# Held adjacency loads, a moved search, paired roots, a filled tail, and slot matrices on ACT in a sparse graph-attention kernel

## Chip, cores and metric

One core of one Trainium2 chip. The metric is device time in microseconds. The kernel before: median of 3 runs 328.07 us (326.17 to 330.56). The profiled execution took 326.77 us, with a span of 325.0 us from the first to the last instruction.

## What is computed

```
h = relu(layernorm(x))                           # x: 4096 x 256
neib_att = tanh(neigh @ Wn1 + bn1) @ Wn2 + bn2   # 4096 x 32
value    = neigh @ Wv + bv                       # 4096 x 128
x_att    = tanh(h @ Wx1 + bx1) @ Wx2 + bx2
ws = leaky_relu(x_att @ neib_att.T, 0.01)
ws = softmax(where(adj > 0, ws, -9e15), axis=1)  # adj: 4096 x 4096 int32, about 4 ones in a row
out = x + concatenate([h @ Wfx + bfx, ws @ value], axis=1)
```

## The kernel before, in words

The 4096 rows are G = 8 groups of 512, each of R = 4 tiles of 128 rows. `adj` (64 MB) is read once, a tile of 2 MB at a time, into NA = 3 buffers. The score of a row is needed only where `adj` is 1, so the kernel finds the columns, gathers the neighbours' rows, and does a softmax over at most 16 of them.

Prologue. For each neighbour group PE makes value and tanh input (`wide_n`), VectorE adds the bias, ACT does the tanh and stores 512 rows of 160 floats into `table` in DRAM (`tanh_rows`, line 767, 8 stores on ACT's own DMA queue). GpSimd sums the values for an average row.

Per tile t: SP loads `adj` tile t (line 366, after `adj_read` of tile t-3). ACT turns it into bf16 bits (`read_adj`, line 753, 3 buffers `bits`). PE multiplies the eight 512-column pieces by powers of two and adds column codes in PSUM `psS` (`search`, lines 581 and 583, 2 banks). VectorE keeps the largest eight of each of four segments (`cells`, line 906).

Per group g: VectorE `rank` and `decode` turn these into up to 16 columns a row (`index`, `pkx`, `extra`). The first J = 3 neighbours of each row are "own", gathered straight from `table` by 12 indirect DMAs on GpSimd (line 451). The rarer others are packed into 2 x 128 slots a tile: `place_extra` (PE, line 594), `extra_places` (VectorE, lines 969 to 979, makes the 0/1 matrices `pick`), `pick_extra` (PE, line 604), `extra_index` (VectorE: copy of the result to `got`, line 987, then `slot` and `xindex`), and 8 more gathers (line 458). `extra_rows` (line 1007) makes the transposed matrices `pickT`, one in the two table tiles `taball`. Then `own_scores` (VectorE), `spread_scores` (PE, line 614), `softmax_in`, the exponential (ACT, line 799), `softmax_out`, `own_sum` (12 multiply-adds, line 1075), `give_back` (PE, line 622), `weigh_extra` (lines 1081 to 1086), `mix` (PE, line 632), `result` (line 1093), store (SP, line 377).
The dense half of group g: `moments` (VectorE), `rstds` (GpSimd, lines 443 and 445, a power of -1/2), `shifts` (line 886), `normalise` (ACT, line 781), `turn_x` (PE), `copy_T` (ACT), `wide_x` (PE), `left_half` (VectorE, line 893), `tanh_hid`, `turn_tx`, `copy_txT`, `make_q`, `keep_q`.

Order. Each engine has its program written out by hand: an iteration i, from -1 to 7, does the dense half and searches of group f = i + 2, the picking of group i + 1 and softmax and sum of group i. All waits are semaphores; an engine that waits holds back everything behind it. GpSimd runs `gather(0)` to `gather(7)` in order, each own first, then others (in group 7 the others lie between the two halves of the own). The gathers fill NCB = 3 buffers; `gather(g)` needs `mix(g - 3)`. At the end a check over all rows decides whether a slow dense path runs; with this input it does not. A program prints the functions that are touched:

## Time and profile before

| what | value |
|---|---|
| median of 3 runs | 328.07 us (326.17 to 330.56) |
| profiled execution | 326.77 us, span 325.0 us |
| busy: PE / VectorE (DVE) / ACT / GpSimd (POOL) | 72% / 67% / 46% / 62% of the span |
| mean granted clock of TensorE | 0.77 of full speed |
| DMA | 93.81 MB, mean 289 GB/s |
| chain that ended last | POOL 22%, DMA 21%, PE 19%, DVE 18%, issue 10%, ACT 6% |

A busy share is a mean over stages with different limits: the slices of the profile show DMA at 7 to 9 tenths up to about 245 us and little after it, ACT with nothing from 270 us on, and PE's granted clock at 5 tenths in five of the last six. What ends a wait in each stage is read from the timelines. In a timeline row stand start, duration, engine, line, operation, output and inputs, shapes, count, and in brackets how long the engine sat idle before and what released it.

### The profile page before, as it was taken

To read this page: it belongs to the slowest core of one execution; us is meant where nothing else is said; L and a number is where in the kernel's file an instruction comes from. 1 tells how busy PE (TensorE), PEld (TensorE's weight loads), DVE (VectorE), ACT (ScalarE), POOL (GpSimd) and SP (SyncE) were. 2 spreads that over 40 slices of the span, in tenths; PEclk is the share of its full clock that TensorE was granted. 3 is DMA by queue.
4 is the path that set the end of the run, shared out by engine and by line. 5 is a ranking of instruction groups with operands and counts; after the bars stand their busy time and mean duration, and the time that the engine had idled before them with its cause. 6 is when DMAs were issued, how large, how long until landed. Compare 5 with 4: busy or idle time off the path is not lost.

```text
span 325.0 us, 4033 instructions
## 1 busy us (share of the span) xinstructions
PE 233.5 (72%) x1182; PEld 171.2 (53%) x1198; DVE 218.8 (67%) x911; ACT 149.2 (46%) x137; POOL 200.5 (62%) x210
## 2 busy tenths in 40 slices
PE   3996806356986986898679879866986892846262
PEld 3993501114646663775457476636654681845262
DVE  3346341705888798789679987984988788683260
ACT  1138218285965486377527654862696310000000
POOL 6464014560678784887678577878777776877300
PEclk9999565959697699679858966995799587557555
DMA  7999996959999999999999899899887213113101
GB/s 276 408 404 420 429 414 234 422 205 383 359 401 413 389 350 389 377 364 376 364 322 376 330 357 346 317 374 374 290 313 269 62 41 99 48 35 112 35 0 70
DMA packets 17433, 93.81 MB, mean 289 GB/s; under 512 B 4480, under 2 KB 6942, under 8 KB 13312
## 3 DMA queue, kind: packets, MB, share of 16 engines
q1 hardware_dynamic: 7632, 77.84, 61.2%
q0 software_dynamic: 7712, 10.69, 10.8%
q10 hardware_dynamic: 2064, 4.99, 3.9%
q8 instruction: 10, 0.16, 0.2%
q14 instruction: 15, 0.12, 0.1%
HBM read 89.12 MB, written 6.82 MB: 295 GB/s over the span
## 4 chain that ended last, share of the span: by engine, by line
POOL 22%; DMA 21%; PE 19%; DVE 18%; issue 10%; ACT 6%; SPq 1%; POOLq 1%; ACTq 0%; DVEq 0%
POOL colsall L451 12%; POOL colsall L458 9%; DMA colsall<-table,xindex 8%; DMA table<-bitsall 7%; PE psS L583 6%; DMA adjt<-adj 6%; ACT bitsall L753 5%; PE psO L614 4%; PE psO L622 2%; DVE xall L1075 2%; PE psO L632 2%; PE psW L555 2%; DVE cand L906 2%; PE psS L581 1%; DVE cand L928 1%
## 5 line engine op out<-in xcount | busy, mean ns | idle before, releaser
L451 POOL DMA_INDIRECT colsall<-table,index x96 | 103.8, 1081 | 43.9 <-issue 33.3
L753 ACT ACTIVATE bitsall<-adjt 128x4096 bf16<-128x4096 int32 x32 | 115.4, 3605 | 15.9 <-DMA table<-bitsall 13.5
L458 POOL DMA_INDIRECT colsall<-table,xindex x64 | 70.0, 1093 | 29.4 <-issue 19.2
L583 PE MATMUL psS<-bitsall,bitdiag 128*128 128x512 bf16 x240 | 73.0, 457 | 3.0 <-issue 3.0
L583 PEld LDWEIGHTS psS<-bitsall,bitdiag 128*128 128x128 bf16 x256 | 25.9, 112 | 42.4 <-issue 27.3
L906 DVE MAX8 cand<-psS 128x8 f32<-128x128 f32 x128 | 28.2, 283 | 19.0 <-PE psS L583 18.6
L799 ACT ACTIVATE prob<-leak 128x64 f32<-128x64 f32 x8 | 2.0, 256 | 74.3 <-DVE leak L1054 74.3
L581 PE MATMUL psS<-colcode,ones 1*128 1x512 f16 x32 | 14.9, 466 | 26.8 <-ACT bitsall L753 26.8
L604 PE MATMUL psE<-pk,pick 128*128 128x47 f32 x128 | 21.0, 342 | 16.4 <-DVE pick L979 16.4
L604 PEld LDWEIGHTS psE<-pk,pick 128*128 128x128 f32 x128 | 19.8, 243 | 18.1 <-DVE pick L979 18.1
L1075 DVE SCALAR_TENSOR_TENSOR xall<-colsall,pnorm,xall 128x128 f32<-128x128 f32 x96 | 25.9, 347 | 0.0
L622 PE MATMUL psO<-pnorm,pick 128*128 128x13 f32 x128 | 18.3, 283 | 9.3 <-DVE pnorm L1063 9.3
L555 PEld LDWEIGHTS psW<-wide_all,rowsT 128*128 128x128 f32 x128 | 23.4, 235 | 2.4 <-issue 1.7
L555 PE MATMUL psW<-wide_all,rowsT 128*128 128x160 f32 x128 | 24.5, 346 | 0.0
L622 PEld LDWEIGHTS psO<-pnorm,pick 128*128 128x128 f32 x128 | 18.3, 226 | 9.5 <-DVE pnorm L1063 9.5
L781 ACT ACTIVATE hgrp<-xall,shift,rstd 128x256 f32<-128x256 f32 x32 | 16.6, 588 | 14.2 <-DVE shift L886 13.7
L581 PEld LDWEIGHTS psS<-colcode,ones 1*128 1x128 f16 x32 | 3.0, 93 | 33.7 <-ACT bitsall L753 31.3
L763 ACT ACTIVATE rowsT<-psT 128x1024 f32<-128x1024 f32 x8 | 8.2, 1021 | 23.8 <-PE psT L528 23.8
L614 PE MATMUL psO<-spread,pickT 128*128 128x13 f32 x64 | 14.3, 369 | 6.0 <-DVE spread L1034 6.0
L614 PEld LDWEIGHTS psO<-spread,pickT 128*128 128x128 f32 x64 | 14.0, 331 | 6.4 <-DVE spread L1034 6.4
L614 PE MATMUL psO<-spread,taball 128*128 128x13 f32 x64 | 14.3, 368 | 4.0 <-DVE spread L1034 4.0
L614 PEld LDWEIGHTS psO<-spread,taball 128*128 128x128 f32 x64 | 13.9, 330 | 4.5 <-DVE spread L1034 4.5
(146 smaller groups left out, 355.0 us busy)
## 6 DMA issues: line engine op xcount, KB each, us to landing
adjt<-adj SPq DMA_DIRECT2D x32, 2048.0 KB, 10.4
xall<-x SPq DMA_DIRECT2D x8, 512.0 KB, 11.8
out<-xall SPq DMA_DIRECT2D x8, 512.0 KB
colsall<-neighT ACTq DMA_DIRECT2D x4, 512.0 KB, 7.9
colsall<-neighT SPq DMA_DIRECT2D x4, 512.0 KB, 9.5
colsall<-table,index POOLq DMA_INDIRECT x96
colsall<-table,xindex POOLq DMA_INDIRECT x64
table<-bitsall ACTq DMA_DIRECT2D x3, 320.0 KB, 21.9
```

The costliest lines, as they stand in the source:

```text
L451: nc.gpsimd.indirect_dma_start(cols[b][:, r, j, :], None, table[:, :], bass.IndirectOffsetOnAxis(ap=index[g % 2][:, r, j:j + 1], axis=0), ...
L458: nc.gpsimd.indirect_dma_start(cols[b][:, e // CH, J + e % CH, :], None, table[:, :], bass.IndirectOffsetOnAxis(ap=xindex[:, e:e + 1], axi ...
L555: last = nc.tensor.matmul(psW[:, o:o + TW], rowsT[g % 2][:, k, r * P:(r + 1) * P], wide_w["x"][:, k, :], start=False, stop=r % 2 == 1 and ...
L581: nc.tensor.matmul(psS[b][:], ones16[:], colcode[:], start=True, stop=False)
L583: last = nc.tensor.matmul(psS[b][:], bitdiag[:, k, :], bits[c][:, k * CELL:(k + 1) * CELL], start=False, stop=k == NK - 1)
L604: last = nc.tensor.matmul(psPick[:, e, :], pick[g % 2][:, r, c * P:(c + 1) * P], pk[:, R * g + r, 0:PKW], start=True, stop=True)
L614: last = nc.tensor.matmul(psSpread[:, e // CH, :], pickT[g % 2][:, e, :], spread[:, e, :], start=e % CH == 0, stop=e % CH == CH - 1)
L622: last = nc.tensor.matmul(psBack[:, e, :], pick[g % 2][:, r, c * P:(c + 1) * P], pnorm[:, r, J:RANKS], start=True, stop=True)
L753: nc.scalar.activation(bits[t % NB], adjt[t % NA][:], ACT.Relu, accum_out=adjsum[:, t:t + 1]).then_inc(adj_read, 1)
L781: nc.scalar.activation(hgrp[:, r, :], xall[:, t, :], ACT.Relu, scale=rstd[:, t:t + 1], bias=shift[:, t:t + 1]).then_inc(h_ready, 1)
L906: nc.vector.max(cand[:, r, 8 * s:8 * s + 8], psS[t % 2][:, s * w:(s + 1) * w]).then_inc(cells_kept, 1)
L1075: nc.vector.scalar_tensor_tensor(xr, cols[b][:, r, j, 0:DO], pnorm[:, r, j:j + 1], xr, ALU.mult, ALU.add).then_inc(own_added, 1)
```

## The change

It has these parts.
- SP: `adj` loads from tile 2 on, and the x tiles of groups 1 and 2, wait until table store 5 has landed; x tiles are loaded a group earlier afterwards. The wait for the output stores moves behind the check's branch.
- PE: one of the two searches at the end of an iteration moves into the next, between `turn_x(f)` and `pick_extra(i + 1)`. At the end 24 matmuls whose results nobody reads (`keep_warm`) fill PE's waits, and the check's matmul moves up.
- GpSimd: roots for two groups in one call, five calls instead of eight.
- VectorE gives up two operations to ACT: the copy of the picked entries to `got`, and the matrices `pickT`, which ACT makes as relu(1 - (row number - wanted)^2), with the sign of the wanted number turned.
- ACT: `read_adj(4)` moves ahead of `copy_txT(0)`; `keep_picked` and `extra_rows` stand ahead of the exponentials.
- VectorE: `shifts(1)` behind `extra_places(0)`, `moments` one group earlier, the last of three own sums of group 7 behind `weigh_extra`, the flag ahead of the last products.

```diff
@@ gpsimd and tables
+    ROOTS = [(0, 1), (1, 3), (3, 5), (5, 7), (7, 8)]
+    ROOTS_BY = [next(n for n, (g0, g1) in enumerate(ROOTS) if g0 <= g < g1) + 1 for g in range(G)]
-            def rstds(g):
-                pool.wait_ge(var_ready, R * (g + 1))
-                nc.gpsimd.tensor_scalar(vareps[:, tiles(g)], meanvar[:, tiles(g), 1], EPS, None, ALU.add).then_inc(vareps_ready, 1)
-                pool.wait_ge(vareps_ready, g + 1)
-                nc.gpsimd.tensor_tensor(rstd[:, tiles(g)], vareps[:, tiles(g)], halfneg[:], ALU.pow).then_inc(rstd_ready, 1)
+            def roots(n):
+                g0, g1 = ROOTS[n]
+                ts = groups(g0, g1)
+                pool.wait_ge(var_ready, R * g1)
+                nc.gpsimd.tensor_scalar(vareps[:, ts], meanvar[:, ts, 1], EPS, None, ALU.add).then_inc(vareps_ready, 1)
+                pool.wait_ge(vareps_ready, n + 1)
+                nc.gpsimd.tensor_tensor(rstd[:, ts], vareps[:, ts], halfneg[:, 0:R * (g1 - g0)], ALU.pow).then_inc(rstd_ready, 1)
-                        if r == 2 and g + 2 < G:
-                            rstds(g + 2)
+                        if r == 2 and g in (0, 1, 3, 5):
+                            roots((0, 1, 3, 5).index(g) + 1)
@@ sync
             load_adj(0)
             load_adj(1)
+            sp.wait_ge(table_stored[5], 16)
+            load_adj(2)
             load_x(1)
-            load_adj(2)
+            load_adj(3)
             load_x(2)
-            load_adj(3)
             for t in range(NA + 1, NT):
                 load_adj(t)
-                if t % R == 1 and t // R + 2 < G:
-                    load_x(t // R + 2)
+                if t in (R, R + 1):
+                    load_x(t - 1)
+                if t % R == 1 and t >= 2 * R and t // R + 3 < G:
+                    load_x(t // R + 3)
...
-            sp.wait_ge(out_stored, 16 * G)
...
+            sp.wait_ge(out_stored, 16 * G)
@@ tensor
+            def check():
+                pe.wait_ge(check_step, 6)
+                nc.tensor.matmul(psCheck, onesf[:], badsum[:], start=True, stop=True).then_inc(check_sum, 1)
+
+            def keep_warm(n):
+                pe.wait_ge(cells_kept, SEG * NT)
+                for k in range(n):
+                    nc.tensor.matmul(psS[0][:], bitdiag[:, k % NK, :], bits[(NT - 1) % NB][:, 0:CELL], start=True, stop=True)
             search(R)
-            search(R + 1)
             for i in range(-1, G):
...
                 if exists(f):
                     turn_x(f)
+                    search(R * f + 1)
                 if exists(i + 1):
                     pick_extra(i + 1)
                 if exists(i):
                     spread_scores(i)
+                if i == G - 1:
+                    check()
+                    keep_warm(10)
+                    pe.wait_ge(prod_ready, G)
+                    keep_warm(8)
...
                 if exists(i):
                     give_back(i)
+                if i == G - 1:
+                    keep_warm(6)
...
                 if exists(f + 1):
                     search(R * (f + 1))
-                    search(R * (f + 1) + 1)
@@ scalar
+            def keep_picked(g):
+                act.wait_ge(picked, g + 1)
+                if g >= 2:
+                    act.wait_ge(prodx_ready, g - 1)
+                nc.scalar.activation(got[g % 2][:], psPick, ACT.Copy).then_inc(got_ready, 1)
+
+            def extra_rows(g):
+                b = g % 2
+                act.wait_ge(got_ready, g + 1)
+                if g >= 2:
+                    act.wait_ge(mixed, g - 1)
...
+                for e in range(E):
+                    nc.scalar.activation(pickT[b][:, e, :], rowno[:], ACT.Square, bias=got[b][:, e, PKR:PKR + 1]).then_inc(away_from, 1)
+                act.wait_ge(away_from, E * (g + 1))
+                nc.scalar.activation(pickT[b], pickT[b], ACT.Relu, bias=1.0, scale=-1.0).then_inc(pickT_ready, 1)
             tanh_hid(0)
+            read_adj(R)
             copy_txT(0)
             normalise(1)
-            read_adj(R)
             read_adj(R + 1)
...
                     read_adj(R * f + 2)
+                if exists(i + 1):
+                    keep_picked(i + 1)
+                    extra_rows(i + 1)
                 if exists(i):
                     exponentials(i)
@@ vector
-                nc.vector.tensor_copy(got[b][:], psPick).then_inc(got_ready, 1)
...
-                nc.vector.tensor_tensor(pickT[b], rowno[:].unsqueeze(1).to_broadcast([P, E, P]),
-                                        got[b][:, :, PKR:PKR + 1].to_broadcast([P, E, P]), ALU.is_equal).then_inc(pickT_ready, 1)
...
                 if g == G - 1:
+                    dve.wait_ge(check_sum, 1)
+                    nc.vector.tensor_scalar(flag[:], psCheck[0:1, :], 0.0, None, ALU.is_gt).then_inc(flag_ready, 1)
                     own_products(g)
                     sum_own()
...
-            shifts(1)
             for i in range(-1, G):
                 if exists(i + 1):
                     keep_q(i + 1)
                     extra_places(i + 1)
+                if i == -1:
+                    shifts(1)
...
-                if exists(i + 1):
-                    extra_rows(i + 1)
                 if exists(i):
-                    own_sum(i)
+                    own_sum(i, range(J if i < G - 1 else J - 1))
...
                     weigh_extra(i)
-                if exists(i + 4):
-                    moments(i + 4)
+                if i == G - 1:
+                    own_sum(i, [J - 1])
+                if i == -1:
+                    moments(3)
+                if exists(i + 5):
+                    moments(i + 5)
```

On PE, around the first pick: `psS` is a search, 128x4 into `psE` is `place_extra(0)`, `psT<-ident,hgrp` is `turn_x(1)`, `psE<-pk,pick` is `pick_extra(0)`. Before:

```order
27 L566 MATMUL psT<-qw,txT 128x132
28 L581 MATMUL psS<-colcode,ones 128x512
29 L583 MATMUL psS<-bitsall,bitdiag 128x512 x8
30 L581 MATMUL psS<-colcode,ones 128x512
31 L583 MATMUL psS<-bitsall,bitdiag 128x512 x8
32 L594 MATMUL psE<-extra,before 128x4
33 L528 MATMUL psT<-ident,hgrp 128x128 x8
34 L604 MATMUL psE<-pk,pick 128x47 x8
```

and now:

```order
27 L576 MATMUL psT<-qw,txT 128x132
28 L591 MATMUL psS<-colcode,ones 128x512
29 L593 MATMUL psS<-bitsall,bitdiag 128x512 x8
30 L604 MATMUL psE<-extra,before 128x4
31 L538 MATMUL psT<-ident,hgrp 128x128 x8
32 L591 MATMUL psS<-colcode,ones 128x512
33 L593 MATMUL psS<-bitsall,bitdiag 128x512 x8
34 L614 MATMUL psE<-pk,pick 128x47 x8
```

The second search now stands behind `turn_x(1)`, between it and the pick; the same holds in every later iteration that has one.

On ACT, one iteration in the middle (`hgrp` is `normalise`, `tx` and `txT` the hidden half, `rowsT` is `copy_T`, `prob` the exponential). Before:

```order
44 L788 ACTIVATE tx<-psW 128x128
45 L795 ACTIVATE txT<-psT 128x128
46 L753 ACTIVATE bitsall,adjsum<-adjt 128x4096
47 L763 ACTIVATE rowsT<-psT 128x1024
48 L753 ACTIVATE bitsall,adjsum<-adjt 128x4096
49 L799 ACTIVATE prob<-leak 128x64
50 L753 ACTIVATE bitsall,adjsum<-adjt 128x4096
```

and now:

```order
54 L776 ACTIVATE bitsall,adjsum<-adjt 128x4096
55 L786 ACTIVATE rowsT<-psT 128x1024
56 L776 ACTIVATE bitsall,adjsum<-adjt 128x4096
57 L824 ACTIVATE got<-psE 128x376
58 L836 ACTIVATE pickT<-rowno,got 128x128 x8
59 L838 ACTIVATE pickT<-pickT 128x1024
60 L842 ACTIVATE prob<-leak 128x64
61 L776 ACTIVATE bitsall,adjsum<-adjt 128x4096
```

Ten instructions for the next group's slots now stand between the `adj` read and the exponential.

On PE, the last iteration (`psO<-spread` is `spread_scores(7)`, `psO<-pnorm` is `give_back(7)`, `psO<-colsall` is `mix(7)`). Before:

```order
177 L614 MATMUL psO<-spread,taball 128x13 x8
178 L622 MATMUL psO<-pnorm,pick 128x13 x8
179 L632 MATMUL psO<-colsall,taball 128x128 x8
180 L687 MATMUL psE<-badsum,onesf 128x1
181 L690 TENSOR_LOAD flag
```

and now:

```order
177 L624 MATMUL psO<-spread,taball 128x13 x8
178 L648 MATMUL psE<-badsum,onesf 128x1
179 L654 MATMUL psS<-bitsall,bitdiag 128x512 x18
180 L632 MATMUL psO<-pnorm,pick 128x13 x8
181 L654 MATMUL psS<-bitsall,bitdiag 128x512 x6
182 L642 MATMUL psO<-colsall,taball 128x128 x8
```

The check's matmul moved ahead, and 18 and 6 matmuls without a reader stand before `give_back(7)` and `mix(7)`.

## Rows read from the trace of the kernel before

**Rows 1.** Who waited for whom, on GpSimd: us in total, times, longest.
```profile
POOL colsall L451 <- DVE index L962: 10.6, 5, 3.4
```
**Rows 2.** DMA queues from 27 to 49 us (q1 SP, q10 ACT): packets, MB, share.
```profile
q1 hardware_dynamic: 727, 7.36, 78.8%
q10 hardware_dynamic: 865, 1.97, 22.6%
```
**Rows 3.** The line of the `adj` loads: landing times of its 32 issues.
```profile
DMA to landing us min/median/max: 7.6/10.4/31.1
```
**Rows 4.** Timeline of GpSimd: first gather, first "others", first own of group 7.
```profile
52.41 1.18 POOL L451 DMA_INDIRECT colsall<-table,index  x1 [6.49 <-issue]
...
82.38 1.00 POOL L458 DMA_INDIRECT colsall<-table,xindex  x1 [10.20 <-DVE xindex L998]
...
275.38 1.07 POOL L451 DMA_INDIRECT colsall<-table,index  x1 [2.32 <-DVE index L962]
```
**Rows 5.** Timelines of ACT, PE and VectorE in the start.
```profile
47.86 3.62 ACT L753 ACTIVATE bitsall<-adjt 128x4096 bf16<-128x4096 int32 x1 [13.45 <-DMA table<-bitsall]
...
63.04 2.07 ACT L781 ACTIVATE hgrp<-xall,shift,rstd 128x256 f32<-128x256 f32 x4 [4.18 <-DVE shift L886]
...
69.30 3.59 PE L583 MATMUL psS<-bitsall,bitdiag 128*128 128x512 bf16 x8
...
73.36 2.18 PE L583 MATMUL psS<-bitsall,bitdiag 128*128 128x512 bf16 x8
...
75.61 0.17 DVE L969 COPY pk<-psE 128x4 f32<-128x4 f32 x1 [12.40 <-PE psE L594]
...
78.38 1.98 PE L604 MATMUL psE<-pk,pick 128*128 128x47 f32 x16 [1.91 <-DVE pick L979]
```
**Rows 6.** Timelines of GpSimd, VectorE and PE, one turn of the two-group loop.
```profile
153.54 0.99 POOL L458 DMA_INDIRECT colsall<-table,xindex  x1 [0.30 <-issue]
...
162.28 0.43 DVE L1022 TENSOR_TENSOR prodx<-colsall,got 128x256 f32<-128x256 f32 x1 [2.68 <-DMA colsall<-table,xindex]
...
163.86 3.59 PE L614 MATMUL psO<-spread,pickT 128*128 128x13 f32 x16 [2.60 <-DVE spread L1034]
...
174.56 1.85 PE L622 MATMUL psO<-pnorm,pick 128*128 128x13 f32 x16
...
178.40 1.98 PE L632 MATMUL psO<-colsall,pickT 128*128 128x128 f32 x16
...
187.01 0.99 POOL L451 DMA_INDIRECT colsall<-table,index  x1 [2.56 <-DVE index L962]
...
214.52 0.99 POOL L458 DMA_INDIRECT colsall<-table,xindex  x1 [0.30 <-issue]
```
**Rows 7.** VectorE: timeline row of the compare; its waits for `place_extra`.
```profile
230.02 1.22 DVE L1007 TENSOR_TENSOR taball<-rowno,got 128x1024 f32<-128x1024 f16 x1
...
DVE pk L969 <- PE psE L594: 17.5, 7, 12.4
```
**Rows 8.** ACT's groups by shape (busy us, mean ns, idle before); the root's line.
```profile
L781 ACT ACTIVATE hgrp<-xall,shift,rstd 128x256 f32<-128x256 f32 x32 | 16.6, 588 | 14.2 <-DVE shift L886 13.7 <-ACT taball L767 0.5
L763 ACT ACTIVATE rowsT<-psT 128x1024 f32<-128x1024 f32 x8 | 8.2, 1021 | 23.8 <-PE psT L528 23.8
...
L799 ACT ACTIVATE prob<-leak 128x64 f32<-128x64 f32 x8 | 2.0, 256 | 74.3 <-DVE leak L1054 74.3
...
L445 POOL TENSOR_TENSOR rstd<-vareps,halfneg x8: 1044/1045/1053, 23.3 to 224.1; 128x4 f32<-128x4 f32 x8
```
**Rows 9.** The last matmuls on PE; SP's wait for the last store.
```profile
309.58 3.59 PE L622 MATMUL psO<-pnorm,pick 128*128 128x13 f32 x16 [6.95 <-DVE pnorm L1063]
...
315.09 3.79 PE L632 MATMUL psO<-colsall,taball 128*128 128x128 f32 x16 [1.91 <-DVE colsall L1086]
...
SPq L397 <- DMA out<-xall: 2.7, 1, 2.7
```

33 lines of the change are left out of this document (13 added, 20 removed).

## The prediction

> **What bounds the kernel now.** I read the chain of work that ended last, then who waited for whom on GpSimd, and then the timelines around the places they name. GpSimd (POOL) issues 20 indirect gathers for each group of 512 rows, 12 "own" (line 451) and 8 "others" (line 458), each of about 1.0 us with 0.3 us of issue behind it, so 26 us a group. From the first "others" at 82.4 us, for which it waited 10.2 us, it hardly stops: what is left is 10.6 us in five waits for `index` [rows 1, 4]. So three stretches matter. **Start**, to 82.4 us: the first gather issues at 52.4, yet the second kind only at 82.4. **Middle**, some 30 us a group (the own gathers of groups 4 and 7 start at 187.0 and 275.4, 29.5 each [rows 4, 6]): one loop is GpSimd alone, the other is two groups long. The last "others" of a group issues at 153.5; VectorE starts on its data at 162.3 (8.7 us of landing); the `index` that comes at the end of that VectorE iteration lets GpSimd go on at 187.0 (24.7 us); it then needs 27.5 us to the last "others" of that group at 214.5 [rows 6]. The sum is 61.0 us, against 2 x 26 plus two root calls and some stretched gathers for GpSimd alone: the two loops are within some 2 us of each other. **Tail**, from the last gather: a serial chain of PE and VectorE in which PE runs at half clock.
>
> **Start, part by part.** The hold: `adj` load 2 and what follows waits until table store 5 has landed. Between 27 and 49 us the SP queue moved 7.36 MB and the ACT queue with the stores 1.97 MB, in 727 and 865 packets: the engines alternate packets, and an adjacency packet is the larger one [rows 2]. Together that is 0.424 MB a us. Alone, the 1.97 MB take 4.6 us, so store 5 lands at about 32.5 and all of them by 34; before, ACT waited 13.5 us for them, to 47.9 [rows 5]. The Trainium skill (DMA: Bandwidth & Descriptors, Queues, rings and completion order) says that an engine serves its queue rows in turn, a packet at a time; the nearly equal packet counts agree. Load 2 then lands 7.6 us after its issue, the shortest landing of the trace [rows 3], at 40, so that ACT reads it 7.5 us earlier than at 47.9 [rows 5]. Behind it stand 2.1 MB each 4.9 us and the x tiles 1.2 us each: load 3 lands at 46.5, 4 at 52.8, 5 at 59. The first gather comes when `index` is there, at 42 instead of 52.4 [rows 4].
>
> But that gain is off the path. What "others" of group 0 waits for is, in the new order: read 4 (3.6 us) done at 56.7; `copy_txT`, `make_q` to 58.3; search 4 at low clock, 0.3 + 3.6 [rows 5], to 62.2; places and pick matrices on VectorE, 2.7 us (75.6 to 78.4 [rows 5]), to 64.9; only now `shifts(1)`, which the change puts behind them; `normalise(1)` 2.1 us [rows 5] to 67.1; read 5 to 70.8; search 5 to 75.0, since it now stands ahead of the pick; the pick, 2.0 us at the high clock as at 78.4 [rows 5] and up to 3.6, to 77.8; from the pick's end to the gather 2.0 us as from 80.4 to 82.4, and 0.4 for the hand-over to ACT: 80.3. Before, 82.4 [rows 4]. **Start: -2.0 us** (bounds: -5 if both searches and the pick run at high clock; +8 in the rival below).
>
> **Middle.** Removed from VectorE: the `pickT` compare, 1.22 us, and the copy of `got` [rows 7]. The compare stands between `pnorm` and the sums; PE meanwhile needs 12.55 us from the first `spread` matmul at 163.86 to the end of `give_back` at 176.41 [rows 6], and VectorE waits for it before `weigh_extra`. So where PE sets the path the 1.22 us bring nothing; I count nothing. If PE were quicker, it would be up to 1.0 a group. Added to ACT, where the shapes are not in the trace. Copy of 376 columns: between 0.26 and 1.02, take 0.5. Eight Squares of 128x128 with one operand pointer: not below 0.2 each (0.26 is one of 64 columns on its own, and those in a row overlap), not above 0.52 (normalise: four of 256 columns with two pointers in 2.07 us); take 0.3, since half the columns and one pointer lie nearer to the first: 2.4. Relu on 1024 columns 1.0 [rows 5, 8]. With gaps 4.2 us a group, bounds 3.1 to 6. The Trainium skill (ScalarE: Activation LUTs, on the cost of an ACTIVATE) adds about 93 ns for a pointer operand, which would give 0.29 each and 2.3 in sum. ACT sits idle 74.3 us ahead of the eight exponentials [rows 8], which hides it; but the exponential now stands behind it. Both follow the pick: the spread matmuls (3.6 us) and five small VectorE instructions (1.3) take 4.9 us, ACT's 4.2, so it is just in time. Without that cover it costs what it overhangs, less the search and `wide_x` that PE does between spread and `give_back` anyway.
>
> Moving one search behind `turn_x` lets `place_extra` go as soon as `extra` is there. VectorE waited for it 17.5 us, 12.4 of them at the start [rows 5, 7]: 5.1 over six iterations, 0.85 each, of which some 0.2 stay. It helps only iterations that wait for no landing. Root calls: a pair costs 1.05 us [rows 8] and a small add ahead of it, 1.3 in all on GpSimd. From "others" of group 0 on, five calls become three; those inside groups 2 and 4 vanish. Two of the three take 8 columns instead of 4: the same at best, twice at worst, 1.0 us. Following the even groups, whose loop is landing, VectorE, gathers: -2.0 at the start, +0.8 in iteration 0 where read 9 and its search now stand ahead of pick and spread, -1.3 in group 2, -1.3 in group 4 gives -3.8 when group 6 is gathered; iteration 5 may add up to 0.8 from the place wait; own gathers of group 7: -4.2. **Middle: -2.2 us**, bounds +1 and -7.
>
> The `sp` order later (x tiles one group sooner, moments too) uses time that was there: no read of `adj` waited for a landing after the first.
>
> **Tail.** Before: last `give_back` 3.6 us, `weigh_extra` 1.8, last mix 3.8, at low clock [rows 9]; at high clock 1.85 and 1.98 [rows 6]. The new idle matmuls, 10 ahead of the last products and 8 behind, run 0.45 us each at the low clock, as those of a search (8 in 3.59): from 302.7 that is nearly gap-free work to where `pnorm` comes. Of two searches in a row the first ran its eight in 3.59 us and the second, from 4.6 us on, in 2.18 [rows 5]; so here the clock has risen by 308.6 or so (times before the shift), and the last ones may hold PE 0.3 us. Four of the 12 sums move under the mix; the other 8 (2.2 us) end 0.3 us behind `give_back`. New chain: 309.6, +2.2, +1.85, +2.0 = 315.6 instead of 318.9: -3.3, less 0.3. **-3.0**, bounds -3.5 and +1.3 (clock stays low: 18 and 6 idle matmuls last longer than the waits they fill). The Trainium skill (TensorE: Matmul & The Clock Gate, HAM oscillation) holds PE gaps to be what loses the clock; the rows of the tail, low after waits of 7 and 2 us [rows 9], agree. The flag and the branch go under the last store, whose wait of 2.7 us [rows 9] moves behind them: **-0.8**, of 2 us between landing and end.
>
> **Sum.** The profiled execution took 326.8 us (span 325.0). 326.8 - 2.0 - 2.2 - 3.0 - 0.8 = 318.8. The median of the three runs, 328.1, is 1.3 higher than that execution, and half a run's scatter above the lowest, 326.2; I say 319.
>
> **Rivals.** (A) as summed, 315 to 322.5; chance 0.47.
> (B) PE stays at the high clock. The search in front of the pick shortens the gap ahead of it, and spread and the next search, 3.6 and 4.1 us, would need about half. Then VectorE's own path binds, from which the 1.22 us compare is gone, about 1 us a group for seven: 312. For it: the moved search. Against: the spread ran at the low clock at 163.9 [rows 6] behind a wait for a landing, and that wait stays. 0.18.
> (C) The middle gains nothing: reads and gathers closer together make landings longer than 8.7 us, or ACT's 4.2 us overhang the exponential. The page's DMA row shows them busy 8 to 9 tenths there already. 326.8 - 2.0 - 3.8 = 321.0, and with 0.6 us a group over five groups 324. 0.20.
> (D) The hold costs more than it frees, and the kernel is slower. Everything from load 2 on hangs on store 5: each us that it lands after 32.5 goes one for one into reads 2 to 5 and the first `xindex`. Break-even is at 40.5; at 44 the time is 318.8 + 11.5 = 330.3. For it: nothing in the trace shows stores alone. Against: at equal packets they cannot be slower than before, and without the large ones each turn is short. 0.15, of which 0.03 over 2% slower.
>
> **Chances.** Faster by over 2% (about what a measurement of this kernel can tell) is below 321.5: 0.43 of A, all of B, 0.04 of C: 0.65. Slower by over 2% is above 334.6: 0.03. Same 0.32. Range 311 to 326: it leaves out about 0.06 of B below and 0.11 of D above, and takes in C with its overhang and -7 in the middle down to 311. A alone: 315 to 322.5.
>
> **What would show it.** Start: read 2 at 40 to 41, first gather near 42, "others" of group 0 near 80.3 with a POOL wait for `xindex` near 10 us still. Middle: own gathers of group 7 near 271; no 1.1 us waits on `pk` line 969; ACT exponentials behind slot matrices with little or no idle time in some groups; 8-column root between 1.0 and 2.1 us. Tail: last `give_back` and mix near 1.9 and 2.0 us, granted clock high at the end. Wrong would be a first "others" outside 77 to 84, or a spread matmul group below 2.5 us in most groups (then B).

## The result, and the profile after

| what | before | changed |
|---|---|---|
| median | 328.19 us (326.17 to 330.56, 4 runs) | 313.6 us (313.4 to 316.0, 4 runs) |
| profiled execution | 326.77 us, span 325.0 us | 313.63 us, span 311.9 us |
| ratio | | 0.957, 95% interval 0.9491 to 0.9649 |

The changed kernel is faster, by 14.6 us or 4.4%. The forecast was 319, with a range of 311 to 326, and 0.65 for faster by over 2%; the time lies inside the range and below its middle. The same kernel, timed again in another group of runs (below), took 315.86 us, ratio 0.9643 (0.9589 to 0.9697), which is nearer to the forecast, so part of the distance is scatter. Five executions that took over 1.5% longer than the fastest of the same kernel are left out of the medians below (322.64 and the profiled 327.11 us without idle matmuls, 317.03 and 318.97 us of the warm start, 330.11 us of the kernel before in the third group), and of the profile at 327.11 us no time of the middle is compared.

The page of the kernel after, its first part and its slices (tenths busy, granted TensorE clock in tenths, DMA):

```profile
span 311.9 us, 4153 instructions
PE 237.9 (76%) x1206; PEld 167.2 (54%) x1222; DVE 207.3 (66%) x895; ACT 180.5 (58%) x217; POOL 195.9 (63%) x204
PEclk9999697757979598789958956895799669555589
DMA  7999999999999999799999989898999313321402
```

ACT's share went from 46% to 58%, since it has the slot matrices now; VectorE lost 11.5 us of work. PEclk ends with 8 and 9, where five of the last six slices were at 5 before: the idle matmuls at work. Timeline of GpSimd, in the columns of [rows 4]: the first gather, the first root call for two groups, the first "others", the own gathers of groups 2 and 7:

```profile
43.19 1.12 POOL L462 DMA_INDIRECT colsall<-table,index  x1 [11.67 <-DVE index L1008]
57.62 1.68 POOL L456 TENSOR_TENSOR rstd<-vareps,halfneg 128x8 f32<-128x8 f32 x1
77.77 0.99 POOL L469 DMA_INDIRECT colsall<-table,xindex  x1 [10.27 <-DVE xindex L1042]
121.86 1.00 POOL L462 DMA_INDIRECT colsall<-table,index  x1 [4.71 <-DVE index L1008]
...
269.53 1.00 POOL L462 DMA_INDIRECT colsall<-table,index  x1 [0.31 <-issue]
```

Against [rows 4], the first gather comes 9.2 us earlier, but the first "others" only 4.6 us; GpSimd waits 10.3 us for `xindex` as it did before. From there on:

| us | before | changed | gain so far | forecast |
|---|---|---|---|---|
| first "others" | 82.38 | 77.77 | 4.6 | 2.0 |
| own gathers of group 7 | 275.38 | 269.53 | 5.9 | 4.2 |
| last gather | 303.40 | 295.51 | 7.9 | 4.2 |
| last `result` starts | 318.91 | 307.71 | 11.2 | 7.2 |
| end of span | 325.0 | 311.9 | 13.1 | 8.0 |

So of the 5.1 us by which the sum fell short, 2.6 came in the start, 2.0 between the first own gather of group 7 and the last one, 0.3 in the tail, 1.1 behind the start of the last `result`, and the middle proper gave 1.0 less than forecast.

ACT in the start (the reads of `adj` tiles 2, 3 and 4, `normalise(1)`, then the new copy, the eight Squares and the Relu), and one exponential in the middle:

```profile
39.45 3.62 ACT L776 ACTIVATE bitsall<-adjt 128x4096 bf16<-128x4096 int32 x1 [4.20 <-DMA adjt<-adj]
45.61 3.62 ACT L776 ACTIVATE bitsall<-adjt 128x4096 bf16<-128x4096 int32 x1 [2.45 <-DMA adjt<-adj]
52.54 3.62 ACT L776 ACTIVATE bitsall<-adjt 128x4096 bf16<-128x4096 int32 x1 [3.06 <-DMA adjt<-adj]
64.14 2.07 ACT L804 ACTIVATE hgrp<-xall,shift,rstd 128x256 f32<-128x256 f32 x4 [7.73 <-DVE shift L932]
75.85 0.48 ACT L824 ACTIVATE got<-psE 128x376 f32<-128x376 f32 x1 [1.53 <-PE psE L614]
76.37 2.44 ACT L836 ACTIVATE pickT<-rowno,got 128x128 f32<-128x128 f16 x8
78.84 1.06 ACT L838 ACTIVATE pickT<-pickT 128x1024 f32<-128x1024 f32 x1
...
134.13 0.24 ACT L842 ACTIVATE prob<-leak 128x64 f32<-128x64 f32 x1
```

The reads no longer wait for the table stores (13.45 us in [rows 5]) but for their own loads, 4.2 us and less. The new work is 0.48 + 2.44 + 1.06 = 4.0 us a group; at 134.13 the exponential stands directly behind the Relu, with no idle time between. Lines of the waits view (us in total, times, longest):

```profile
ACT prob L842 <- DVE leak L1090: 28.1, 5, 20.5
PE psE L604 <- DVE extra L1005: 13.0, 6, 4.3
DVE prodx L1056 <- DMA colsall<-table,xindex: 8.3, 3, 3.8
DVE pk L1015 <- PE psE L604: 5.8, 2, 3.3
```

ACT's idle time ahead of the exponentials fell from 74.3 us in [rows 8] to 28.1, and VectorE's waits for `place_extra` from 17.5 us to 5.8 [rows 7]; now it is PE that waits there, for `extra`. The tail on PE (`spread`, the check, the first 18 idle matmuls, of which the trace has 17, `give_back`, 6 idle ones, `mix`) and the last `result`:

```profile
292.54 3.59 PE L624 MATMUL psO<-spread,taball 128*128 128x13 f32 x16 [2.38 <-DVE spread L1068]
296.78 5.12 PE L654 MATMUL psS<-bitsall,bitdiag 128*128 128x512 bf16 x17 [0.24 <-issue]
301.74 1.89 PE L632 MATMUL psO<-pnorm,pick 128*128 128x13 f32 x16
303.48 1.46 PE L654 MATMUL psS<-bitsall,bitdiag 128*128 128x512 bf16 x6
305.62 2.05 PE L642 MATMUL psO<-colsall,taball 128*128 128x128 f32 x16 [0.69 <-DVE colsall L1122]
307.71 0.69 DVE L1129 TENSOR_TENSOR xall<-psO,xall 128x512 f32<-128x512 f32 x1 [1.09 <-PE psO L642]
```

Against [rows 9], `give_back` takes 1.89 us instead of 3.59 and `mix` 2.05 instead of 3.79.

### The profile page after: what moved, and what is told of

Same layout as the page of the kernel before. It is cut to its first block, busy times and chain, and to the rows that moved or that the text cites. A ratio compares the mean times of both kernels' runs of the same rounds, so it can differ in the third digit from the quotient of the medians.

```text
span 311.9 us, 4153 instructions
## 1 busy us (share of the span) xinstructions
PE 237.9 (76%) x1206; PEld 167.2 (54%) x1222; DVE 207.3 (66%) x895; ACT 180.5 (58%) x217; POOL 195.9 (63%) x204
## 4 chain that ended last, share of the span: by engine, by line
PE 27%; POOL 21%; DMA 17%; DVE 14%; issue 11%; ACT 7%; SPq 1%; POOLq 0%; ACTq 0%; DVEq 0%
POOL colsall L462 12%; DMA adjt<-adj 12%; PE psS L593 11%; POOL colsall L469 8%; ACT bitsall L776 4%; PE psW L565 3%; PE psO L624 3%; DMA colsall<-table,xindex 3%; PE psO L632 2%; PE psE L614 2%; DMA table<-bitsall 2%; PE psO L642 2%; PE psS L591 2%; PE psT L538 1%; DVE cand L974 1%
## 5 line engine op out<-in xcount | busy, mean ns | idle before, releaser
L593 PE MATMUL psS<-bitsall,bitdiag 128*128 128x512 bf16 x241 | 81.7, 494 | 2.4 <-issue 1.3
L804 ACT ACTIVATE hgrp<-xall,shift,rstd 128x256 f32<-128x256 f32 x32 | 16.6, 588 | 12.0 <-DVE shift L932 11.5
L565 PEld LDWEIGHTS psW<-wide_all,rowsT 128*128 128x128 f32 x128 | 21.5, 218 | 2.4 <-issue 1.9
L565 PE MATMUL psW<-wide_all,rowsT 128*128 128x160 f32 x128 | 22.3, 325 | 0.0
L614 PE MATMUL psE<-pk,pick 128*128 128x47 f32 x128 | 18.3, 316 | 3.0 <-DVE pick L1025 3.0
L632 PE MATMUL psO<-pnorm,pick 128*128 128x13 f32 x128 | 16.6, 269 | 2.4 <-DVE pnorm L1099 2.4
L842 ACT ACTIVATE prob<-leak 128x64 f32<-128x64 f32 x8 | 2.0, 252 | 28.2 <-DVE leak L1090 28.1
L538 PE MATMUL psT<-ident,hgrp 128*128 128x128 f32 x64 | 12.1, 351 | 7.5 <-ACT hgrp L804 5.6
L624 PE MATMUL psO<-spread,taball 128*128 128x13 f32 x64 | 12.0, 330 | 6.4 <-DVE spread L1068 6.4
L1033 DVE SCALAR_TENSOR_TENSOR slot<-got,colid,negslot 128x104 f32<-128x104 f32 x8 | 2.6, 323 | 20.9 <-ACT got L824 20.9
L548 PE MATMUL psW<-wide_all,colsall 128*128 128x160 f32 x64 | 11.4, 341 | 5.1 <-DMA colsall<-neighT 5.1
L624 PEld LDWEIGHTS psO<-spread,taball 128*128 128x128 f32 x64 | 11.6, 280 | 6.9 <-DVE spread L1068 6.9
```

Of the source, the lines that this page charges most:

```text
L565: last = nc.tensor.matmul(psW[:, o:o + TW], rowsT[g % 2][:, k, r * P:(r + 1) * P], wide_w["x"][:, k, :], start=False, stop=r % 2 == 1 and ...
L593: last = nc.tensor.matmul(psS[b][:], bitdiag[:, k, :], bits[c][:, k * CELL:(k + 1) * CELL], start=False, stop=k == NK - 1)
L614: last = nc.tensor.matmul(psPick[:, e, :], pick[g % 2][:, r, c * P:(c + 1) * P], pk[:, R * g + r, 0:PKW], start=True, stop=True)
L624: last = nc.tensor.matmul(psSpread[:, e // CH, :], pickT[g % 2][:, e, :], spread[:, e, :], start=e % CH == 0, stop=e % CH == CH - 1)
L632: last = nc.tensor.matmul(psBack[:, e, :], pick[g % 2][:, r, c * P:(c + 1) * P], pnorm[:, r, J:RANKS], start=True, stop=True)
L804: nc.scalar.activation(hgrp[:, r, :], xall[:, t, :], ACT.Relu, scale=rstd[:, t:t + 1], bias=shift[:, t:t + 1]).then_inc(h_ready, 1)
```

## Experiments

Twelve kernels ran in three groups; the kernels of a group ran on one chip beside the kernel before (327.64, 327.56 and 327.42 us there). The last three columns are starts in the profile, in us: the first gather of "others", the first own gather of group 7, the last `result`.

| kernel | median us (runs) | ratio, 95% interval | first "others" | own, group 7 | last result |
|---|---|---|---|---|---|
| changed, first | 313.6 (4) | 0.957, 0.9491 to 0.9649 | 77.77 | 269.53 | 307.71 |
| changed, again | 315.86 (6) | 0.9643, 0.9589 to 0.9697 | 80.24 | 270.36 | 310.12 |
| before + hold | 323.84 (9) | 0.9898, 0.9863 to 0.9933 | 76.95 | 273.15 | 316.14 |
| changed, no hold | 316.88 (4) | 0.9698, 0.9639 to 0.9756 | 79.70 | 268.80 | 307.59 |
| searches back | 317.36 (4) | 0.9705, 0.9642 to 0.9768 | 77.61 | 270.48 | 311.36 |
| slots on VectorE | 317.67 (4) | 0.9701, 0.9639 to 0.9762 | 80.71 | 272.84 | 312.54 |
| single roots | 317.95 (4) | 0.9745, 0.9676 to 0.9814 | 77.62 | 272.57 | 311.37 |
| no idle matmuls | 319.14 (3) | 0.9732, 0.9666 to 0.9797 | 79.55 | | |
| store wait first | 316.65 (4) | 0.9657, 0.9596 to 0.9718 | 80.11 | 272.30 | 310.23 |
| shift early | 314.82 (4) | 0.9603, 0.9529 to 0.9677 | 75.78 | 267.87 | 308.93 |
| warm start | 313.64 (4) | 0.9595, 0.9529 to 0.9661 | 78.06 | 269.65 | 307.37 |
| early and warm | 317.48 (6) | 0.9686, 0.9631 to 0.9742 | 73.40 | 272.87 | 312.96 |
| warm middle | 314.65 (6) | 0.9615, 0.956 to 0.9669 | 78.80 | 268.88 | 308.84 |

The ten runs of the changed kernel together have a median of 315.5 us (312.89 to 317.08); a difference below some 2 us between rows of this table is not resolved.

**The hold.** Taken out of the changed kernel, and put alone into the kernel before:

```diff
             load_adj(1)
-            sp.wait_ge(table_stored[5], 16)
             load_adj(2)
```

> The changed kernel without the wait of the load queue for table store 5; all else stays. Theory (the hold brings reads 2 to 5 forward, but the first xindex by less, since the places, shifts(1), normalise(1) and search 5 follow each other after read 4): read 2 near 47, first gather near 51, first 'others' at 81 to 82 instead of 77.8, time 313.6 + 3.7 = about 317. Rival (all of the 8 us that read 2 moves reach the end): first 'others' at 85 to 86, time about 321.5. Rival (the hold is hidden behind the later waits): 313.6 within 1 us.

> The kernel before with the hold alone (load 2 waits for table store 5, load order as in the change). Theory: index of group 0's second part comes at 57, as in the changed kernel, so shifts(1) at 57.4 instead of 62.8; normalise, reads 4 and 5, both searches follow; first 'others' at 76.5 to 77.5 instead of 82.4, time 328.1 - 5 = about 323. Rival (the hold needs the moved search and read 4 to be worth anything): first 'others' above 80, time 326 or more.

Alone it is worth 1.0% (0.9898), that is 3.8 us, and its first "others" stands at 76.95, 5.4 us earlier than before. Taken out, the first "others" moves by only 1.9 us, to 79.70. ACT and PE in that kernel:

```profile
47.74 3.62 ACT L775 ACTIVATE bitsall<-adjt 128x4096 bf16<-128x4096 int32 x1 [12.18 <-DMA table<-bitsall]
51.35 3.60 ACT L775 ACTIVATE bitsall<-adjt 128x4096 bf16<-128x4096 int32 x1
55.11 3.60 ACT L775 ACTIVATE bitsall<-adjt 128x4096 bf16<-128x4096 int32 x1
65.59 2.07 ACT L803 ACTIVATE hgrp<-xall,shift,rstd 128x256 f32<-128x256 f32 x4 [6.62 <-DVE shift L931]
...
75.24 2.50 PE L613 MATMUL psE<-pk,pick 128*128 128x47 f32 x16
```

Read 2 starts 8.3 us later than with the hold (47.74 against 39.45), but reads 3 and 4 then follow without a gap, because their loads landed while ACT waited for the stores. Read 4 starts at 55.11 against 52.54, 2.6 us later, and `normalise(1)` 1.45 us later. Of the first gather's 10 us, 1.45 us are left where it counts, and 0.5 us more is the clock of the pick, 2.50 us against 2.03. Against the second profile of the changed kernel even less is left: `normalise(1)` starts at 65.16 there and the first "others" at 80.24, 0.5 us behind the kernel without the hold. In the kernel before, read 4 started at 65.02, because it stood behind `normalise(1)`; the hold alone brings it to 59.95, its place in ACT's program alone (the kernel without the hold) to 55.11, and both to 52.54. The two parts mostly take the same gain. In the time, 316.88 against 315.5 is not resolved, so what the hold is worth inside the change stays open; only alone it is shown.

**The searches.** Both at the end of an iteration again, as before:

```diff
                     turn_x(f)
-                    search(R * f + 1)
 ...
                     search(R * (f + 1))
+                    search(R * (f + 1) + 1)
```

with `shifts(1)` ahead of the loop, as there.

> The changed kernel with the two searches back at the end of each iteration, ahead of the places; shifts(1) must then stand ahead of the loop, or the engines would wait for each other in a ring. Compare with e8_shift_early, which has the same early shift. Theory: place_extra waits for the second search again, about 1.1 us in most iterations, and VectorE's wait on line 1015 comes back; but PE has no wait in front of turn_x and keeps the high clock through turn_x and pick. First 'others' near 75.5, middle from own gathers of group 2 to group 7 at 148 to 150; time 312 to 315. Rival (the moved search is what shortens the middle): 3 us or more slower than e8_shift_early in the middle alone.

VectorE waits 16.6 us for `place_extra` again, 9.8 of them in the start (5.8 us in the changed kernel), and GpSimd waits 9.56 us for group 2's `index` at 125.74, against 4.71 at 121.86. Against the first profile of the changed kernel it is 1.0 us behind at group 7 and 3.7 us at the last result, against the second 0.1 and 1.2. From the first "others" to group 7 it needs 192.9 us, the kernel with the early shift 192.1, so the rival of 3 us in the middle is not borne out. With 317.36 us, outside the 312 to 315 expected, the kernel is 1.9 us above the ten runs, at the edge of what is resolved.

**Slot matrices on VectorE.** The copy and the compare of before are put back:

```diff
-                    keep_picked(i + 1)
-                    extra_rows(i + 1)
@@ vector
+                nc.vector.tensor_copy(got[b][:], psPick).then_inc(got_ready, 1)
+                if exists(i + 1):
+                    extra_rows(i + 1)
```

> The changed kernel with the copy of the picked entries and the compare that makes the slot matrices back on VectorE, where they stood; ACT is rid of 10 instructions a group. Theory (PE sets the path between the spread matmuls and give_back, so the 1.22 us compare is covered, and the copy stands in a wait): first 'others' within 0.5 us of 77.8, own gathers of group 7 within 1.5 us of 269.5, time 313.6 to 315. Rival (VectorE is the bound of the middle): 1.8 us a group in seven groups, own gathers of group 7 at 278 or later, time about 324.

Its median is 2.2 us above the ten runs and outside what was expected. Between the first "others" and group 7 it needs 192.1 us; the changed kernel needed 191.8 and 190.1, and 192.2 in the kernel of the store wait, which is the same up to its last instructions. The rival's 278 at group 7 did not come (272.84). So the profile shows no cost of VectorE's 1.22 us beyond the scatter, and the intervals of the ratios overlap: unresolved, at most some 2 us.

**Single roots.** Eight calls of 4 columns again:

```diff
-    ROOTS = [(0, 1), (1, 3), (3, 5), (5, 7), (7, 8)]
+    ROOTS = [(g, g + 1) for g in range(G)]
```

> The changed kernel with a root call for each group, placed as before the change (group 1 ahead of the gathers, then one in each of gathers 0 to 5). From the first 'others' on that is five calls of 1.6 us on GpSimd instead of two of 2.3 (8 columns took 1.67 to 1.77 instead of 1.04) and one of 1.6: 1.8 us more. Theory (GpSimd waits for the index in three or four of the groups, so most of it falls into those waits): own gathers of group 7 later by 0 to 1 us, time 313.6 to 315. Rival (GpSimd's own work is the bound): 1.8 to 2.6 us later, time 316. First 'others' unchanged.

The start is the same (77.62), and group 7's own gathers start at 272.57: 195.0 us from the first "others", 2.8 to 4.8 us more than in the three profiles with the same middle as the changed kernel. The ratio, 0.9745, has an interval that touches the changed kernel's second one only from 0.9676 to 0.9697. The calls themselves explain only part of it: five of 1.3 us against three, two of which take 0.6 to 0.7 us longer for eight columns (1.67 to 1.77 us against 1.04), make 1.2 us. The rest came as longer waits for landings, 5.23 and 5.81 us in two groups; but the kernel with the store wait first has waits of 3.92 and 7.13 us in the same groups and needs 192.2 us, so no run parts that from scatter. That work taken from GpSimd counts is likely by these rows, and not shown.

**The tail.** Without the 24 idle matmuls:

```diff
-                    keep_warm(10)
-                    pe.wait_ge(prod_ready, G)
-                    keep_warm(8)
 ...
-                    keep_warm(6)
```

> The changed kernel without the 24 matmuls that nobody reads. Theory (they hold PE's clock through the last group): the last give_back takes 3.6 us instead of 1.9 and the last mix 3.8 instead of 2.0, of which weigh_extra starts 1.5 to 1.7 later and the result 3.3 later; nothing changes ahead of the last spread; time 316.9. Rival (the split own sum is what shortened the tail): less than 1 us slower.

Its last matmuls:

```profile
310.74 3.59 PE L632 MATMUL psO<-pnorm,pick 128*128 128x13 f32 x16 [6.08 <-DVE pnorm L1094]
316.24 3.78 PE L642 MATMUL psO<-colsall,taball 128*128 128x128 f32 x16 [1.91 <-DVE colsall L1117]
```

They are the times of [rows 9] again, and from the last gather to the last result it takes 15.5 us, as before, against 12.2 with them: 3.3 us. The split own sum and the moved check are still in this kernel, so they alone shorten nothing. The median is 3.6 us above the ten runs.

**The wait for the output.** Ahead of the check's branch again:

```diff
+            sp.wait_ge(out_stored, 16 * G)
             sp.wait_ge(flag_ready, 1)
```

> The changed kernel with the load queue's wait for the output stores back ahead of the check's branch. Theory (load of the flag and branch, about 1 us, now lie under the landing of the last store): end of the span 0.8 to 1.9 us later after the last result, which took 3.5 us to the end of the span in the changed kernel and 5.4 before the change. Rival: the 1.9 us come from the flag's place on VectorE and not from the wait, then no change. Either is at the edge of what the median can tell; the profile decides.

From the start of the last `result` to the end of the span it takes 5.4 us; in the changed kernel, with the wait behind the branch, 4.2, and before 6.1. So the order of the waits is worth 1.2 us of the 1.9 gained, by one profile; the 0.7 left belong to what else moved there (the check's matmul, the flag), and no run parted them. Ten of the eleven profiles with the wait behind the branch have 4.1 to 4.2 us there, but the one without idle matmuls has 5.2, since SP waited 2.8 us for its last store and not 1.8: a landing can move this term by 1 us.

**The start again.** `shifts(1)` ahead of `extra_places(0)`:

```diff
                     keep_q(i + 1)
+                    if i == -1:
+                        shifts(1)
                     extra_places(i + 1)
```

> The changed kernel with one line moved: shifts(1) on VectorE ahead of extra_places(0) instead of behind it. In the changed kernel VectorE is idle for 3.3 us there and normalise(1) waits 7.7 us for this shift. Theory: shift at 59.5 instead of 64.0, normalise, turn_x, read 5, search 5 and pick move by about 4.5 as far as load 5 has landed (issued about 49, so by 61); first 'others' at 73.5 to 75 instead of 77.8, time 313.6 - 3 = about 310.5. Rival (load 5 or the clock of PE holds it): first 'others' within 1 us of 77.8, same time.

`normalise(1)` starts at 60.70 instead of 64.14, 3.4 us earlier, and search 5 begins at 66.43 instead of 69.87; but the pick takes 3.48 us instead of 2.03, and the first "others" gains 2.0 us. At the last result nothing is left against this profile (308.93 against 307.71), and the median, 314.82, is far from the 310.5 expected. Against the second profile of the changed kernel, whose pick was as slow, it is 4.5 us earlier at the first "others", 2.5 at group 7 and 1.2 at the last result. This led to the last group of runs: is it the clock at the pick that makes the start scatter, and does a better start bring anything?

> The changed kernel once more, to have it on the same chip as the three beside it, and to see how much one program scatters in the start. Theory: 313 to 316 us. The first pick on TensorE runs at a clock that differs from run to run of one program (2.03, 2.50 and 3.48 us in three programs that are the same up to there), so the first others start anywhere in 77.6 to 80.1 us and the time moves by up to 2.3 us with it. Rival (the start is fixed by the program, and the 77.8 us of the first profile is its true value): 77.8 again, pick 2.0 us.

The changed kernel again, PE and GpSimd at the first pick, and the same of the first profile behind it:

```profile
71.42 3.59 PE L593 MATMUL psS<-bitsall,bitdiag 128*128 128x512 bf16 x8
74.81 3.49 PE L614 MATMUL psE<-pk,pick 128*128 128x47 f32 x16
80.24 1.00 POOL L469 DMA_INDIRECT colsall<-table,xindex  x1 [12.11 <-DVE xindex L1042]
```

```profile
73.79 2.03 PE L614 MATMUL psE<-pk,pick 128*128 128x47 f32 x16
```

One and the same program: the pick took 2.03 us at the high level of the clock in one profile and 3.49 at the low level in the other, and the first "others" starts at 77.77 or at 80.24. Of these 2.5 us the pick is 1.5; it also started 1.0 us later, 0.5 of that because search 4 took 3.59 us and not 3.06. Two more kernels have this start unchanged: with the store wait first the pick took 3.48 us ("others" at 80.11), without the idle matmuls of the tail 2.35 (79.55). (The 2.50 us that the expectation names is the kernel without the hold, which is not the same up to there.) The forecast had 80.3 with a pick of about 2.8. The rival, a start fixed by the program, is out.

Idle matmuls in the first iteration, which change no result, each 512 columns on an unused bank:

```diff
+                    if i == -1:
+                        idle(1, 10)
                     turn_x(f)
+                    if i == -1:
+                        idle(1, 3)
                     search(R * f + 1)
```

> The changed kernel with 13 idle matmuls of 512 columns in iteration -1: 10 between place_extra(0) and turn_x(1), where TensorE waited 5.15 us, and 3 between turn_x(1) and search 5, where it waited 1.6 us. Theory (those gaps are what drops the clock ahead of the first pick): search 5 takes 2.2 us or less instead of 3.6, the pick 1.9 to 2.0 us always, first others at 76.2 to 76.8 us instead of 77.8 to 80.1, and the time 1.5 to 2.5 us below that of the changed kernel beside it. Rival (the idle matmuls are at the low clock, 0.45 us each, and hold up turn_x or the search; the clock rises only behind them): search 5 still 3.6 us, no gain, at most 1 us lost. Second rival: the start gains 1.5 us and the middle eats it, as a landing or GpSimd itself binds: same time.

```profile
61.35 2.32 PE L652 MATMUL psS<-bitdiag 128*128 128x512 bf16 x10
66.54 1.09 PE L538 MATMUL psT<-ident,hgrp 128*128 128x128 f32 x8 [2.88 <-ACT hgrp L813]
67.47 1.40 PE L652 MATMUL psS<-bitdiag 128*128 128x512 bf16 x3
70.14 0.60 PE L591 MATMUL psS<-colcode,ones 1*128 1x512 f16 x1 [1.27 <-ACT bitsall L785]
70.68 3.59 PE L593 MATMUL psS<-bitsall,bitdiag 128*128 128x512 bf16 x8
74.07 2.03 PE L614 MATMUL psE<-pk,pick 128*128 128x47 f32 x16
```

My theory failed here: search 5 still took 3.59 us. The clock was still high at 61.35, so the ten took 0.23 us each and not the 0.45 that I had sized them by; they ended 2.9 us before `turn_x`. That still took 1.09 us, but the three behind it took 0.47 each, and search 5, behind a gap of 1.3 us, was all at the low level. The same start ran again in the last kernel below: there search 5 took 2.62 us and the pick 3.49, so the pick of 2.03 us here is not the idle matmuls' doing. The median, 313.64, is within scatter of the changed kernel.

With `shifts(1)` early as well, the gaps are short enough to be filled (5 idle matmuls ahead of `turn_x(1)`, 6 behind it):

> shifts(1) ahead of extra_places(0), and 5 idle matmuls ahead of turn_x(1) and 6 behind it. With the shift early the gap ahead of turn_x is near 2 us and that behind it near 2.5 us, and in the run without idle matmuls the pick ran at the low clock, 3.48 us, first others at 75.8 us, time as the changed kernel. Theory (it was the clock that took back the early shift's gain): pick 2.0 us, search 5 2.2 us, first others near 74, and 311 to 313 us, about 2 us below the changed kernel. Rival (the start is no longer what counts: the middle takes back what it gains, as group 7's own gathers came at 267.9 with the early shift against 269.5, yet the end was the same): first others near 74 but the time within 1 us of the changed kernel.

```profile
66.30 1.90 PE L593 MATMUL psS<-bitsall,bitdiag 128*128 128x512 bf16 x8
68.04 1.88 PE L614 MATMUL psE<-pk,pick 128*128 128x47 f32 x16
...
73.40 0.99 POOL L469 DMA_INDIRECT colsall<-table,xindex  x1 [5.30 <-DVE xindex L1051]
...
177.50 1.00 POOL L469 DMA_INDIRECT colsall<-table,xindex  x1 [0.30 <-issue]
190.92 0.49 DVE L1065 TENSOR_TENSOR prodx<-colsall,got 128x256 f32<-128x256 f32 x1 [10.27 <-DMA colsall<-table,xindex]
214.49 1.07 POOL L462 DMA_INDIRECT colsall<-table,index  x1 [8.87 <-DVE index L1017]
```

Now the clock does what was wanted, the pick takes 1.88 us, and the first "others" comes at 73.40, 6.8 us earlier than in the changed kernel beside it. Yet the kernel takes 317.48 us (314.94 to 318.88), where 6.8 us less than 315.86 would be 309: the lead is lost in every run, though the 1.6 us more are not resolved. The profile, which is of the slowest of the six, shows one place where it goes. The last "others" gather of group 3, issued at 177.50, has landed when VectorE starts at 190.92, 13.4 us later, against 8.2 us in the changed kernel (179.44 to 187.67), and GpSimd then waits 8.87 us for an `index`. The table of stretches, lines of the kernel after and then of this one (us, busy and instructions of PE, PEld, DVE, ACT and POOL, granted clock, DMA share, GB/s):

```profile
60.00:150.00 90.00, 70.38 (x348) 44.66 (x351) 65.72 (x306) 71.47 (x83) 57.34 (x56) 0.81 0.97 380
150.00:250.00 100.00, 84.37 (x439) 59.30 (x446) 73.79 (x318) 74.77 (x91) 76.12 (x71) 0.80 0.89 325
```

```profile
60.00:150.00 90.00, 74.87 (x371) 47.36 (x370) 66.58 (x311) 71.58 (x83) 60.45 (x57) 0.80 1.00 394
150.00:250.00 100.00, 81.09 (x436) 55.12 (x434) 72.33 (x309) 71.63 (x84) 71.92 (x69) 0.82 0.86 312
```

The earlier start is used: 35.5 MB move from 60 to 150 us instead of 34.2, and the DMA engines have no time free. But from 150 to 250 us it is 31.2 MB instead of 32.5; the sum is 66.7 MB in both.

Two readings are open. One is that an earlier start runs into full DMA engines, so that landings of gathers grow. From the first "others" to group 7 the kernels need 199.5 us (start 73.40), 192.1 (75.78), 196.2 (76.95, order of before), 195.0 (77.62, single roots), 192.9 (77.61, searches back), 191.8 (77.77), 191.6 (78.06), 190.1 (78.80, warm middle), 189.1 (79.70), 192.2 (80.11), 190.1 (80.24), 192.1 (80.71, slots on VectorE) and 193.0 (82.38, before). The earliest start has the longest middle, but the next one has lost hardly anything, and the engines were 0.99 busy from 60 to 150 us there and in the warm middle (192.1 and 190.1 us). The other is a single late landing that has nothing to do with the start. Such landings occur without an early start too: without the idle matmuls, with the first "others" at 79.55, the profile at 327.11 us has one of 14.3 us in group 4:

```profile
225.20 0.43 DVE L1051 TENSOR_TENSOR prodx<-colsall,got 128x256 f32<-128x256 f32 x1 [13.06 <-DMA colsall<-table,xindex]
```

The medians say that the lead of 6.8 us does not reach the end; full DMA engines as its cause are argued and not shown, since no run took bytes away and only one profile has the early start.

Last, the clock in the middle: 5 more idle matmuls ahead of the spread matmuls in iterations 0 to 5.

```diff
+                if exists(i) and exists(f):
+                    idle(0, 5)
                 if exists(i):
                     spread_scores(i)
```

> The 13 idle matmuls of the start, and 5 more ahead of the spread matmuls in each of iterations 0 to 5, where TensorE waits 1.1 to 2.5 us. Tests the forecast's case B: what the middle is worth if TensorE stays at the high clock. Theory (TensorE between spread and give_back sets VectorE's path in the iterations with a low clock): spread falls from 3.6 and 2.9 us to 1.9, the search behind it from 3.6 to 1.9 to 2.2, give_back ends 3 us earlier in groups 2 and 5, own gathers of group 7 2 to 4 us earlier than in the kernel with the idle matmuls of the start alone, time 1 to 3 us lower. Rival (landings of the others' data and GpSimd's own 26 us a group bind, and VectorE only moves its wait): spread fast, waits of prodx for the landing longer by the same amount, own gathers of group 7 within 1 us, time the same. Second rival: the clock stays low ahead of the spread in spite of them and they only delay it: up to 1 us a group lost.

Spread took 1.85 us in groups 0, 1 and 3, 1.96 in group 5, and was still low in groups 2 and 4 (3.59 and 3.19), where PE waits longer; the granted clock from 60 to 250 us rose from 0.81 to 0.87. The waits for the landing of the others' data rose from 8.3 us over 3 and 12.9 over 5 (the two profiles of the changed kernel; 13.6 with the slots on VectorE) to this:

```profile
DVE prodx L1068 <- DMA colsall<-table,xindex: 18.4, 6, 5.4
```

Group 7's own gathers start at 268.88, and the median is 314.65: the same time within scatter. That fits the rival, in which PE's gain becomes VectorE's wait for data.

No version beats the changed kernel by more than the scatter; the shift ahead, the warm start and the warm middle are 0.7, 1.9 and 0.9 us below its ten runs.

## Why the prediction was right, and where it was not

**What bounds it.** The forecast had one loop of GpSimd and one of landing, VectorE and gathers, within a few us of each other. Nothing contradicts it: the single roots point at the first and the longer waits for landings with a warm PE at the second, neither beyond the scatter of the times. What the forecast did not weigh as a limit are the DMA engines, 0.97 and 0.95 busy from 60 to 150 us in the two profiles (0.94 before); it named their load only for case C.

**Start, forecast -2.0; measured -4.6 and -2.1.** The steps of the hold came nearly to the us (its own sum gives 46.1 and 52.2 for loads 3 and 4, where it says 46.5 and 52.8): read 2 at 39.45 (40), reads 3 and 4 at 45.61 and done by 56.2 (46.5 and 56.7), first gather 43.2 (42), place and pick matrices done 0.9 us earlier than said, read 5 at 69.7 (70.8), the wait for `xindex` 10.3 (near 10). The hand-over to ACT is 0.48 us. The term that was open was the pick, "2.0 us at the high clock and up to 3.6"; the forecast took 2.8, and four executions with this start show 2.03, 2.35, 3.48 and 3.49, so that the start's gain is 2.1 to 4.6 us by luck of the clock and of what stood 1.0 us later ahead of the pick. Case D did not come: SP issued load 2 at 32.2 us in the first profile and 32.5 in the second, so store 5 landed where it was put (32.5), and the load was there 7.2 us later, at 39.45. What the forecast did not part is the hold from read 4's new place on ACT: without the hold the first "others" is 1.9 us later than in the first profile, 0.5 of that the clock's, and 0.5 earlier than in the second.

**Middle, forecast -2.2; measured -1.2 and -2.9.** The parts: for the roots the forecast saved two calls of 1.3 us and took off up to twice 1.0; by their rows they save 1.2, and the kernel without them was 2.8 us or more behind at group 7. The compare taken from VectorE "brings nothing": its undoing is unresolved, at most 2 us. ACT's share was 4.0 us (4.2), with 2.44 for the eight Squares (2.4). The Trainium skill (ScalarE: Activation LUTs, What ACT_TABLE_LOAD costs) gave 2.3 for these, by the pointer operand's price, and the trace agrees. The exponential stands directly behind the slots at 134.13, as "just in time" had it, and no kernel showed that it costs. The waits on `place_extra` fell as said; in iterations 1, 3 and 4 PE ran `turn_x` (1.94 us instead of 1.07) and part of the pick at the low clock now, which takes back some of the 0.65 us an iteration. No part of the middle's gain is resolved by itself: the same middle took 189.1 to 192.2 us in five profiles.

**Last group's gathers, forecast 0; measured -2.0 and -1.5.** From group 7's first own gather to the last one it took 28.0 us before and 26.0 and 26.5 after. All of it is in gathers that took longer than 1.0 us: 19 steps of 1.3 us are 24.8 us, and the excess of the stretched gathers was 3.2 us before and 1.2 and 1.8 after, which gives the 28.0, 26.0 and 26.5. In the other kernels the same excess is 0.7 (warm start) to 3.9 us (searches back), with 3.3 where only the shift was moved. So these 1.5 to 2 us are most likely chance and no gain of the change; the forecast should have carried them in its range as a term of its own.

**Tail, forecast -3.0; measured -3.3 and -2.3.** `give_back` 1.89 (1.85) and `mix` 2.05 (2.0). The kernel without idle matmuls shows 3.3 us. The "0.3 us" for which idle matmuls may hold PE was 0.1 in the first profile (`give_back` 301.74, `pnorm` 301.39 and 0.23 long) but 1.2 in the second:

```profile
298.95 5.48 PE L654 MATMUL psS<-bitsall,bitdiag 128*128 128x512 bf16 x18
302.81 0.23 DVE L1099 TENSOR_TENSOR pnorm<-prob,zinv 128x64 f32<-128x64 f32 x1
304.27 1.85 PE L632 MATMUL psO<-pnorm,pick 128*128 128x13 f32 x16
```

There the last spread waited 3.85 us longer for data, the 18 idle matmuls began at 298.95 instead of 296.78, and `pnorm`, ready at 303.04, found PE busy with them. That is the 13.2 us from last gather to last result against 12.2. The mechanism was named; its size depends on how late spread is. Six idle matmuls fewer, at some 0.24 us each (an estimate from the six in 1.46 us behind `give_back`), would end ahead of `pnorm` in both; what the clock would do in the gap that opens is not known, and this wasn't run.

**End, forecast -0.8; measured -1.9.** The term was mis-sized: the order of the waits alone is 1.2 in one profile, the rest is not parted.

**Cases.** A, as summed, is nearest to what happened: the first median, 313.6, is below its 315 to 322.5, the second, 315.86, and that of the ten runs, 315.5, are just inside. Against the kernel before beside it, 12 us were gained where the sum had 8.0; of the 4 us between, the stretched gathers (1.5 to 2.0) are most likely chance, the end (1.1) a term too small, and the rest is within the scatter of the start. B (PE stays high) happened in part: the spread took 2.64, 1.94, 3.59, 2.88, 1.94 and 3.59 us in groups 0 to 5, against 3.59 in all of them before. But its time, 312, was worked out on the wrong bound: with the granted clock from 60 to 250 us at 0.87 instead of 0.81 the kernel takes 314.65 us, beside longer waits for landings. C, at 321 to 324, lies outside all ten runs; its mechanism, reads and gathers closer together that land later, is one of the two readings of the start that was lost in the kernel with the early shift and the idle matmuls.
